# An AdaLN block on eight cores: transposes, quantised tiles and the turn to the feed-forward stage in another order

**Trace summary.** How to read it: one execution, slowest core, us unless ns; L and a number is a source line. 1 busy time by engine, 2 the same in 40 slices (tenths; PEclk the granted TensorE clock), 3 DMA queues, 4 the chain that set the end, 5 groups by cost and what they waited for, 6 DMA issues and landing times.

```text
span 1332.0 us, 17433 instructions; the slowest of 8 cores (1317.4 to 1332.0 us)
## 1 busy us (share of the span) xinstructions
PE 1219.0 (92%) x6408; PEld 573.7 (43%) x6408; DVE 573.8 (43%) x995; ACT 389.6 (29%) x483; POOL 137.2 (10%) x169
## 2 busy tenths in 40 slices
PE   4968898999999999998999976999899989999997
PEld 1444443444544444443444432444344434443443
DVE  0467843387787776554555544014102310330021
ACT  2455951012221222444454421420241024003400
POOL 2200005000000000111212100101100110010011
PEclk9978998999999999999999997999999999998999
DMA  8976777266767665588777799303200310120001
GB/s 278 323 251 194 212 206 221 72 194 225 216 209 246 228 216 169 198 256 245 232 268 271 242 293 310 144 1 111 79 0 17 126 48 1 48 79 33 0 32 63
DMA packets 85523, 218.38 MB, mean 164 GB/s; under 512 B 24224, under 2 KB 32416, under 8 KB 85440
## 3 DMA queue, kind: packets, MB, share of 16 engines
q1 hardware_dynamic: 56400, 170.99, 39.6%
q0 software_dynamic: 12144, 42.09, 8.9%
q10 hardware_dynamic: 16896, 4.20, 1.4%
HBM read 179.49 MB, written 37.75 MB: 163 GB/s over the span
## 4 chain that ended last, share of the span: by engine, by line
PE 76%; DVE 8%; DMA 7%; issue 4%; ACT 2%; ACTq 0%; SPq 0%; POOL 0%; DVEq 0%; POOLq 0%
PE PS L1053 37%; PE PS L1313 17%; PE PS L1357 17%; DMA ST<-wq_in 2%; DMA R<-wfcT_in 2%; PE PS L1168 2%; DMA ST<-wfcT_in 2%; ACT BC L973 1%; DVE R L783 1%; DVE mcol L735 1%; PE PS L1306 1%; DMA R<-wmod_in 1%; DVE R L578 1%; PE PS L1343 1%; DMA ST<-wmod_in 1%
## 5 line engine op out<-in xcount | busy, mean ns | idle before, releaser
L1053 PE MATMUL PS<-VT,R 128*128 128x512 bf16 x1024 | 232.5, 384 | 5.0 <-DVE BC L527 3.7
L1053 PE MATMUL PS<-KF,QS 128*128 128x512 bf16 x1024 | 234.1, 379 | 1.3 <-ACT XR L884 0.9
L1313 PE MATMUL PS<-R,KF 128*128 128x512 bf16 x1024 | 229.6, 383 | 0.0
L1357 PE MATMUL PS<-VT,R 128*128 128x512 bf16 x1024 | 226.3, 379 | 0.0
L1042 ACT ACTIVATE R<-PS,bfc,qsc 128x512 bf16<-128x512 f32 x128 | 99.2, 777 | 276.5 <-PE PS L1313 276.4
L1053 PEld LDWEIGHTS PS<-VT,R 128*128 128x128 bf16 x1024 | 100.4, 99 | 126.3 <-issue 11.6
L1313 PEld LDWEIGHTS PS<-R,KF 128*128 128x128 bf16 x1024 | 98.2, 98 | 123.3 <-issue 11.7
L1357 PEld LDWEIGHTS PS<-VT,R 128*128 128x128 bf16 x1024 | 99.5, 98 | 118.7 <-issue 1.0
L1053 PEld LDWEIGHTS PS<-KF,QS 128*128 128x128 bf16 x1024 | 98.0, 98 | 110.9 <-issue 2.5
L1053 PE MATMUL PS<-R 128*128 128x512 bf16 x384 | 93.0, 398 | 5.9 <-DVE R L578 3.2
L821 DVE CAST MA<-PS 16x512 bf16<-16x512 f32 x16 | 11.0, 687 | 188.0 <-PE PS L1343 187.4
(11 more groups left out here) (138 smaller groups left out, 1060.8 us busy)
## 6 DMA issues: line engine op xcount, KB each, us to landing
ST<-wfcT_in SPq DMA_DIRECT2D x44, 512.0 KB, 7.8
ST<-wpjT_in SPq DMA_DIRECT2D x44, 512.0 KB, 6.1
ST<-wmod_in SPq DMA_DIRECT2D x25, 512.0 KB, 5.4
R<-wfcT_in SPq DMA_DIRECT2D x20, 512.0 KB, 7.0
R<-wpjT_in SPq DMA_DIRECT2D x20, 512.0 KB, 5.0
ST<-x_in SPq DMA_DIRECT2D x17, 512.0 KB, 7.5
R<-wmod_in SPq DMA_DIRECT2D x16, 512.0 KB, 8.0
XR<-x_in POOLq DMA_DIRECT2D x16, 512.0 KB, 7.9
```

The lines of the kernel that those rows point to most:

```text
L1053: return e.matmul(out=out, lhsT=lhsT, rhs=rhs, start=(k == 0), stop=(k == n - 1))
L1313: i_ = e.matmul(out=bank(oc % 8), lhsT=KF[:, o:o + 128], rhs=h2(tb)[:, ic * 512:(ic + 1) * 512], start=False, stop=(ic == 7))
L1357: e.matmul(out=bank(BO + vc), lhsT=hid(hc)[:, tt * 128:(tt + 1) * 128], rhs=VT[:, o:o + 512], start=(hc == 0), stop=False)
```

**Starting point.**

- three runs, median (lowest to highest): 1334.7 us (1332.58 to 1343.26)
- profiled execution, time; span of its slowest core: 1333.58 us; 1332.0 us
- spans of the eight cores: 1317.4 to 1332.0 us
- granted TensorE clock, mean, slowest core: 0.973 of full speed
- busy: TensorE / VectorE / ScalarE / GpSimd: 1219.0 / 573.8 / 389.6 / 137.2 us
- HBM read / written: 179.49 / 37.75 MB
- chain that ended last: TensorE / VectorE / DMA / issue: 76 / 8 / 7 / 4%

**Reference program.**

```python
ga = (2 * (ga >= 0) - 1) * jnp.maximum(jnp.abs(ga), 0.25)
gb = (2 * (gb >= 0) - 1) * jnp.maximum(jnp.abs(gb), 0.25)
h = _layernorm(x, axis=-1) * (1 + ca) + sa
x = x + ga * _L0_attn_ref(h, Wk, Wq, Wv, Wa, Wb)
h = _layernorm(x, axis=-1) * (1 + cb) + sb
x = x + gb * _L0_ffn_ref(h, W_fc, b_fc, A_fc, B_fc, W_proj, b_proj, A_proj, B_proj)
# attention: e = q (k Wa^T)^T, alpha = softmax(e), out = alpha (v Wb^T); one head of width 1024
# feed-forward: two linear layers (1024 to 4096 to 1024) with gelu between them; each weight is
# rounded to 8 bits by one scale for the whole matrix, and has a low-rank term of rank 16
```

**Patch.** In the loop the transposes of the heads of tile i-2 stand behind the first score quarter. In tiles 10 to 15 the quantised tiles are 5 before and 5 after the first row maximum (3 after it in tile 15), where they were 2 and 8 (6). In the last tile the low-rank weights are prepared before the second row maximum, the first row tile is normalised before the last evictions, and two transposes use a second PSUM bank. In the turn the first four row tiles are transposed between parts of the last values, the projection of tile 14 goes to bank 0, and the heads and projection of tile 15 stand within the first group of the first layer. Standard deviations of the first six row tiles are taken in tile 8; the loads of the first rows stand ahead of those of the weights. In the feed-forward blocks the transposes for the next block stand after each first half, and the small product between two blocks stands before the last half.

```diff
@@ -25,9 +25,10 @@
...
 AMAX_A = [0, 0, 3, 3, 3, 4, 4, 4, 4] + [0] * 7
 AMAX_B = [0, 0, 2, 2, 2, 9, 8, 8, 8] + [0] * 7
-QUANT_A = [0] * 10 + [2, 2, 2, 2, 2, 2]
-QUANT_B = [0] * 9 + [6, 8, 8, 8, 8, 8, 6]
+QUANT_A = [0] * 10 + [5, 5, 5, 5, 5, 5]
+QUANT_B = [0] * 9 + [6, 5, 5, 5, 5, 5, 3]
 I_FIN = 9
+N_EARLY = 6
 NQO = 6
@@ -237,6 +238,16 @@
...
         return n % 4 if n < 24 else 4 + n % 2
+    def head_bank(t):
+        return BTA if t == 14 else BTB
+    def proj_bank(t):
+        return 0 if t == 14 else BO
+    def ff_bank(kt):
+        return 2 + kt % 2 if kt < 4 else BTA + kt % 2
     def tokens_after(n):
@@ -362,10 +373,6 @@
...
                     load(n)
                     n += 1
-            all_stored(e, range(32))
-            e.wait_ge(sm["sB"], NQT)
-            e.wait_ge(sm["hown"], 4)
             wf3 = wfq_hbm.rearrange("(i p) f -> p i f", p=128)
             kf3 = KF[:].rearrange("p (i f) -> p i f", i=8)
@@ -379,11 +386,16 @@
...
                             in_=x1_hbm[kt * 128:(kt + 1) * 128, :]
                             ).then_inc(sm["fx%d" % (kt % 2)], 16)
-            wf_load(0)
             e.wait_ge(sm["qz2"], 64)
             e.wait_ge(sm["x1s0"], 64)
             fx_load(0)
             fx_load(1)
+            all_stored(e, range(32))
+            e.wait_ge(sm["sB"], NQT)
+            e.wait_ge(sm["hown"], 4)
+            wf_load(0)
             wf_load(1)
             e.wait_ge(sm["gbst"], 16)
@@ -408,6 +420,10 @@
...
                     kt = tb * 4 + tt
                     s = kt % 2
+                    if tb < 3:
+                        if tt == 0:
+                            e.wait_ge(sm["x1s%d" % (tb + 1)], 64)
+                        fx_load(kt + 4)
                     if kt >= 2:
                         e.wait_ge(sm["outd%d" % s], 16 * (kt // 2))
@@ -415,10 +431,6 @@
...
                     e.dma_start(out=res[s], in_=x1_hbm[kt * 128:(kt + 1) * 128, :]
                                 ).then_inc(sm["rl%d" % s], 16)
-                    if tb < 3:
-                        if tt == 0:
-                            e.wait_ge(sm["x1s%d" % (tb + 1)], 64)
-                        fx_load(kt + 4)
         @blk.gpsimd
@@ -661,7 +673,7 @@
...
                 for ic in range(8):
                     i_ = e.tensor_scalar(out=ahT[:, ic * 128:(ic + 1) * 128],
-                                         in0=bankT(BTB)[:, ic * 128:(ic + 1) * 128],
+                                         in0=bankT(head_bank(t))[:, ic * 128:(ic + 1) * 128],
                                          scalar1=cols["ca"][:, ic:ic + 1],
                                          scalar2=cols["sa"][:, ic:ic + 1],
@@ -671,7 +683,8 @@
...
                 for vc in range(2):
                     e.wait_ge(sm["op"], 2 * t + vc + 1)
-                    e.tensor_tensor(out=XR[:, vc * 512:(vc + 1) * 512], in0=bank(BO + vc),
+                    e.tensor_tensor(out=XR[:, vc * 512:(vc + 1) * 512],
+                                    in0=bank(proj_bank(t) + vc),
                                     in1=XR[:, vc * 512:(vc + 1) * 512], op=OP.add
                                     ).then_inc(sm["x1v"], 1)
@@ -692,9 +705,41 @@
...
             def evict_a(i, g):
+                b_ = BTB if i == NQT - 1 and g == 1 else BTA
                 e.wait_ge(sm["trA"], 2 * i + g + 1)
-                e.tensor_copy(out=alphaT[:, g * 1024:(g + 1) * 1024], in_=bankT(BTA)
+                e.tensor_copy(out=alphaT[:, g * 1024:(g + 1) * 1024], in_=bankT(b_)
                               ).then_inc(sm["tAe"], 1)
+            def ff_norm(kt):
+                e.wait_ge(sm["fx%d" % (kt % 2)], 16 * (kt // 2 + 1))
+                if kt >= 2:
+                    e.wait_ge(sm["ftr"], kt - 1)
+                e.tensor_scalar(out=QS[:, (kt % 2) * 1024:(kt % 2 + 1) * 1024],
+                                in0=ST[:, (kt % 2) * 1024:(kt % 2 + 1) * 1024],
+                                scalar1=mv2[:, 2 * kt:2 * kt + 1], scalar2=rstd2[:, kt:kt + 1],
+                                op0=OP.subtract, op1=OP.mult).then_inc(sm["fxn"], 1)
+            def ff_evict(kt):
+                tb, tt = kt // 4, kt % 4
+                e.wait_ge(sm["ftr"], kt + 1)
+                if tb == 0 and tt == 0:
+                    e.wait_ge(sm["qz2"], 64)
+                if tb >= 2 and tt == 0:
+                    e.wait_ge(sm["fc"], 32 * (tb - 1))
+                for ic in range(8):
+                    o = ic * 512 + tt * 128
+                    i_ = e.tensor_scalar(out=h2(tb)[:, o:o + 128],
+                                         in0=bankT(ff_bank(kt))[:, ic * 128:(ic + 1) * 128],
+                                         scalar1=cols["cb"][:, ic:ic + 1],
+                                         scalar2=cols["sb"][:, ic:ic + 1],
+                                         op0=OP.mult, op1=OP.add)
+                i_.then_inc(sm["fh2"], 1)
+            def ff_l1(tb):
+                e.wait_ge(sm["l1mm"], tb + 1)
+                e.tensor_copy(out=l1, in_=bank(BTA)).then_inc(sm["l1e"], 1)
             mk, ak, qk = 16, 0, 0
@@ -722,6 +767,9 @@
...
                 if i == I_FIN:
                     scales2()
+                    e.wait_ge(sm["std2"], 1)
+                    e.reciprocal(out=rstd2[:, 0:N_EARLY], in_=std2[:, 0:N_EARLY]
+                                 ).then_inc(sm["rs2"], 1)
                 for _j in range(MACS[i]):
                     mac(mk)
@@ -731,6 +779,8 @@
...
                     quant1(qk)
                     qk += 1
+                if i == NQT - 1:
+                    lora_ops()
                 e.wait_ge(sm["sB"], i + 1)
                 e.tensor_reduce(out=mcol[:, m + 2:m + 3], in_=pE, axis=AX.X, op=OP.max,
@@ -754,53 +804,24 @@
...
                                         in1=ga_bc[:, (g % 2) * 512:(g % 2 + 1) * 512], op=OP.mult
                                         ).then_inc(sm["vev"], 1)
+                if i == NQT - 1:
+                    e.wait_ge(sm["rs2"], 1)
+                    ff_norm(0)
                 evict_a(i, 0)
                 evict_a(i, 1)
                 if i == I_FIN - 1:
                     scales()
-            lora_ops()
+            ff_norm(1)
             sums(15)
+            ff_evict(0)
             head_scale(14)
+            ff_norm(2)
+            ff_evict(1)
+            ff_norm(3)
             residual(14)
...
-            e.wait_ge(sm["qz2"], 64)
-            all_stored(e, range(32, 64))
-            e.wait_ge(sm["std2"], 1)
-            e.reciprocal(out=rstd2[:, 0:14], in_=std2[:, 0:14]).then_inc(sm["rs2"], 1)
-            e.wait_ge(sm["rs2"], 1)
-            ff_norm(0)
-            for kt in range(4):
-                if kt + 1 < 4:
-                    ff_norm(kt + 1)
-                ff_evict(kt)
+            ff_evict(2)
+            ff_evict(3)
             ff_l1(0)
             head_scale(15)
@@ -810,7 +831,8 @@
...
                             op0=OP.mult).then_inc(sm["gbs"], 1)
             e.wait_ge(sm["std2"], 2)
-            e.reciprocal(out=rstd2[:, 14:16], in_=std2[:, 14:16]).then_inc(sm["rs2"], 1)
+            e.reciprocal(out=rstd2[:, N_EARLY:16], in_=std2[:, N_EARLY:16]
+                         ).then_inc(sm["rs2"], 1)
             e.wait_ge(sm["rs2"], 2)
             e.wait_ge(sm["gbs"], 2)
@@ -820,10 +842,10 @@
...
                     e.tensor_copy(out=l2[32 * j:32 * j + 16, :],
                                   in_=bank(0)[32 * j:32 * j + 16, :]).then_inc(sm["l2e"], 1)
+                if tb < 3:
+                    ff_norm(4 * tb + 4)
                 for tt in range(4):
                     kt = tb * 4 + tt
-                    if tb < 3:
-                        ff_norm(kt + 4)
                     for vc in range(2):
                         e.wait_ge(sm["pj"], 2 * kt + vc + 1)
@@ -836,10 +858,14 @@
...
                                         in1=res[kt % 2][:, vc * 512:(vc + 1) * 512], op=OP.add
                                         ).then_inc(sm["outv"], 1)
-                    if tb < 3:
-                        ff_evict(kt + 4)
-                if tb < 3:
-                    ff_l1(tb + 1)
+                        if tb < 3 and vc == 0 and tt < 3:
+                            ff_evict(kt + 4)
+                            ff_norm(kt + 5)
+                        if tb < 3 and vc == 1 and tt == 2:
+                            ff_evict(kt + 5)
+                        if tb < 3 and vc == 0 and tt == 3:
+                            ff_l1(tb + 1)
         @blk.scalar
@@ -952,7 +978,8 @@
...
                 e.wait_ge(sm["trB"], 2 * i + g + 1)
                 o = 2048 + g * 1024
-                e.activation(out=alphaT[:, o:o + 1024], in_=bankT(BTA), func=AF.Copy
+                b_ = BTB if i == NQT - 1 and g == 1 else BTA
+                e.activation(out=alphaT[:, o:o + 1024], in_=bankT(b_), func=AF.Copy
                              ).then_inc(sm["tBe"], 1)
@@ -982,6 +1009,12 @@
...
                     quant2(qk)
                     qk += 1
```

(71 more changed lines are left out.)

**Predicted.** TensorE was taken to bound the kernel, so its standstill is what can be won. Terms of 14 + 4 + 13.5 + 14 = 45.5 us gave a forecast of 1290 us, 1277 to 1307 us in 8 of 10 cases.

**Outcome.** Change in run time: -3.1%.

The changed kernel took 1289.5, 1294.1 and 1302.2 us; five runs of the kernel before on the same chip took 1335.5 us in the median. The ratio is 0.9689 with a 95% interval of 0.9652 to 0.9726, about 41 us faster. Runs that were slowed on one die by a lower TensorE clock (here two more, of 1346.2 and 1502.2 us) are left out of all times and ratios.

A forecast was written before the change was run, and what follows sets the result against it.

The forecast's parts named there:

- The block ends: Feed-forward block ends: row evictions (13.4 us) and small product's copy (4.6 us), three of four places moved under projections; 13.5 us won.
- The heads: Start of query tiles: TensorE's wait for ScalarE's head copy is covered by a score quarter in front; about 14 us won.
- 5 + 5: Attention tiles: quantising 5 and 5 frees the ring's slots earlier, against the 6.0 us wait for rescaled weights; 4 us won.
- The turn: Between attention and feed-forward: new order puts evictions under the last values; 14 us won, as rows may come late.
- The bound of 23 us: The turn: 18.4 us of TensorE idle plus about 5 us of slow clock, given as 23 us.
- the fear that two row loads come late behind the weights: The turn: with transfers saturated, rows 2 and 3 may come late behind weights; 14 us won.
- The way to the other side: Quantisations wait for loads in six tiles (18 us), last tile's maximum and turn for small loads (25 us); about 1333 us.

**Why the prediction was right.**

The forecast of 1290 us, in a range of 1277 to 1307 us, held: the kernel took 1289.5 to 1302.2 us, 0.9689 of the time before. The main cause of the gain is that TensorE's standstill at the three feed-forward block ends went away, and the slow clock behind it: from the second group of the first layer to the end the kernel takes 484.3 us instead of 503.4 us in the mean over the cores, 19.1 of 37.2 us won. With those blocks alone put back this stage took 504.0 us again and the kernel 1309.5 us. That the sum of 45.5 us came as near as it did to the 41 us of the ratio is partly luck: the block ends brought 5.6 us more than their term and the turn some 6 us less, and the runs are too few to size the other two terms.

- **The block ends, forecast 13.5 us, measured 19.1 us.** The mechanism was right: evictions and the small product's copy moved under projections of 6.9 us. The term was mis-sized, since it summed only the waits. These were 13.9 us for the three ends on every core before. The work behind them ran slowly at 15 of the 24 block ends of the eight cores: the small product's eight matmuls then took up to 3.57 us, at a granted clock of 0.50, instead of 1.89 us at 1.00, and at ten of these ends the first group behind them up to 9.39 us from its start to the next group's, instead of 7.34 us. In the mean that is 4.5 us per core. Of the 19.1 us, 0.7 us stay unexplained. The granted clock of 0.50 is 1.2 of 2.4 GHz. The Trainium skill, "TensorE: Matmul & The Clock Gate", Part 1, gives 1.2 GHz for an idle array and 2.4 GHz for a busy one; the readings of 0.50 and 1.00 agree.
- **The heads, forecast 14 us, measured about 9.5 us.** The wait for the head copy, 12.5 us in twelve tiles, went as forecast, and a tile without other waits fell from 34.5 to 33.3 us. With the heads alone put back the kernel took 1298.8 us, 0.9760 of before, 9.5 us less gain; the intervals are too wide to call 14 us wrong. What the term left out is that the time won can be waited for again: in tiles 10 to 13, where 4.8 us were to be had, the cores took 138.1 us in the mean with the heads moved, and 138.0 us without a single late load when the heads alone were put back. Two other executions of the same loop took 133.8 and 135.9 us there, so this loss comes and goes. That a shorter tile leaves the loads of the next weights less time fits this; no run shows it by itself.
- **5 + 5, forecast 4 us, not shown.** The step that failed is that five quantised tiles on either side of the first row maximum, instead of two and eight, would free the ring's slots earlier and so take the wait for late loads away. In tiles shortened by the heads it changed places: VectorE then waited for loads ahead of the residual, and TensorE 9.5 us behind it on the slowest core. With the split of two and eight put back the waits stood at the second row maximum again, on seven of eight cores, and the time could not be told apart (0.9723, 0.9681 to 0.9765, against 0.9689; 4.5 us, give or take some 7). Beyond a clean passage the four tiles took 0.6 to 4.9 us in four executions with five and five, so the split's own worth stays open.
- **The turn, forecast 14 us, measured 11.3 us less 3.4 us in the last two tiles.** The bound of 23 us (18.4 us idle and some 5 us of slow clock) came out, and so did the fear that two row loads come late behind the weights: they made TensorE wait 6 to 13 us, by core. With them alone moved ahead the turn fell from 50.2 to 37.7 us, 23.8 us under the 61.5 us before, and the kernel to 1278.4 us. What the sum left out was the price of preparing the low-rank weights ahead of the last row maximum, before their loads had landed: two tiles took 70.0 us where they take 66.6 us with that preparation behind the loop. The net is 7.9 us; with the turn alone put back the same two stages lost 10.2 less 3.4, 6.8 us.
- **The way to the other side** (loads that come late eat the gain, about 1333 us) named three mechanisms, and all three show: waits for loads ahead of the residual (1.48 to 4.36 us in three of the tiles on the slowest core, not in six), for the low-rank weights (3.9 us), and for the rows (8.5 us). Together they were 21.9 us on that core, half of the 43 us that it set down.

The profiled execution is the slowest of the three (1302.2 us), and its two slowest cores took 146 us from flip to flip in tiles 10 to 13, where the others took 133.3 to 139.3 us. Why just these two had later loads was not tried.

**What to carry to other kernels.**

Price a standstill of TensorE as the wait and, beside it, the work behind it that may run at half clock: here 13.9 us of waits were worth 19.1 us. That is a mean: the same wait was followed by slow work at 15 block ends and by none at 9. Before moving work ahead of a critical step, look when its loads are issued and what is queued ahead of them; work that needs a late load turns a free wait into a critical one. In a stretch that loads megabytes of weights, put the small loads that the next instruction needs in front of them: two loads of 512 KB moved up were worth 12.5 us of 50.2 us, with the DMA as full as before.

**What the runs showed of the hardware.**

The DMA engines' share did not tell whether loads would be late: at a share of 0.99 (252 GB/s) the two row loads landed in 5.6 us and TensorE did not wait for them, and at 0.95 (260 GB/s) they landed in 17.7 us and it waited 8.5 us. The order of issue on the one queue made the difference. The Trainium skill, "DMA: Bandwidth & Descriptors", "Queues, rings and completion order", says that each DMA engine takes the descriptors of a ring in their order; the two landings agree with it. The issue itself was held too: SyncE spent 6.5 and 4.8 us on issuing the two row loads behind the weights, which the 17.7 us contain, and 0.3 us on each ahead of them.

Whether the clock falls behind a wait cannot be read from the wait alone: behind the same 3.45 us at the block ends of the kernel before, the small product took 3.57, 1.89 and 2.65 us on one core, at a granted clock of 0.52, 1.00 and 0.68, and the first group behind it was slow in the third case only (8.75 us for its 32 matmuls instead of 7.08 us). In the attention loop of the changed kernel 32 matmuls behind a wait of 1.48 us took 7.07 us at a granted clock of 1.00, and behind waits of 3.68 and 4.36 us 8.63 and 8.75 us at 0.81 and 0.80.
